# Delta-rule attention and MoE: the first two levels of the decayed key products formed in one product, with new orders on all engines

**Profiler page.** The page is one execution under the profiler, slowest core; times in us unless marked ns, Lnnn a source line. Parts: engine busy times, 40 slices in busy tenths (PEclk is TensorE's granted clock), DMA queues, the critical chain, the costliest instruction groups (busy, mean ns, idle before and its releaser), DMA issues.

```text
span 649.0 us, 25701 instructions; the slowest of 8 cores (633.8 to 649.0 us)
## 1 busy us (share of the span) xinstructions
PE 563.3 (87%) x10712; PEld 460.2 (71%) x10712; DVE 468.1 (72%) x1117; ACT 401.1 (62%) x943; POOL 265.8 (41%) x351
## 2 busy tenths in 40 slices
PE   1758889898999998989898989899988989889996
PEld 1646767676777876767776766678776778778885
DVE  4568686868697768786876968677687964686676
ACT  2567476767686757576767575757576655354452
POOL 6243543535354434343444544344253324223441
PEclk9868598979899899889798989897879998889999
DMA  8011010101010101010101010101000001111430
GB/s 232 29 34 35 4 36 2 36 3 36 2 38 3 37 2 37 3 36 3 36 3 37 2 36 3 36 3 36 3 4 2 4 6 49 36 62 54 126 97 33
DMA packets 8882, 20.65 MB, mean 32 GB/s; under 512 B 1088, under 2 KB 4416, under 8 KB 8768
## 3 DMA queue, kind: packets, MB, share of 16 engines
q1 hardware_dynamic: 8768, 19.01, 9.7%
HBM read 17.96 MB, written 1.05 MB: 29 GB/s over the span
## 4 chain that ended last, share of the span: by engine, by line
PE 57%; ACT 15%; DVE 13%; issue 11%; POOL 1%; DMA 1%; POOLq 0%; DVEq 0%; ACTq 0%
PE bank L1598 8%; PE bank L1451 7%; PE bank L1452 6%; PE bank L1453 6%; PE bank L1760 5%; PE bank L1700 4%; DVE kq L963 3%; PE bank L1675 3%; ACT junk L665 2%; PE bank L1731 2%; PE bank L1708 2%; ACT L479 2%; PE bank L1512 2%; PE bank L1716 2%; ACT kqr L555 2%
## 5 line engine op out<-in xcount | busy, mean ns | idle before, releaser
L336 POOL TENSOR_TENSOR kl<-kl,tot 128x256 f32<-128x256 f32 x96 | 65.0, 677 | 155.8 <-PE bank L1598 155.8
L1598 PE MATMUL bank<-kq,kl 128*32 128x32 f32 (+1 forms) x2304 | 82.3, 219 | 12.0 <-DVE kq L963 8.9
L1598 PEld LDWEIGHTS bank<-kq,kl 128*32 128x32 f32 (+1 forms) x2304 | 69.8, 131 | 26.2 <-issue 12.5
L963 DVE TENSOR_TENSOR kq<-kq,tot 128x512 f32<-128x512 f32 x96 | 84.7, 882 | 2.7 <-PE bank L1598 2.7
L1451 PE MATMUL bank<-xhi,whi 128*128 128x512 f32 x168 | 80.7, 480 | 3.1 <-DVE xall L1127 2.1
L1452 PE MATMUL bank<-xlo,whi 128*128 128x512 f32 x168 | 69.0, 411 | 0.0
L1453 PE MATMUL bank<-xhi,wlo 128*128 128x512 f32 x168 | 68.5, 408 | 0.0
L314 POOL TENSOR_TENSOR wlo<-wraw,whi 128x768 fp32r<-128x768 f32 x18 | 34.1, 1899 | 41.4 <-ACT whi L704 41.4
L1451 PEld LDWEIGHTS bank<-xhi,whi 128*128 128x128 f32 x168 | 33.5, 200 | 17.4 <-issue 10.5
L350 POOL TENSOR_TENSOR tot<-a 128x256 f32<-128x256 f32 x16 | 9.8, 613 | 77.2 <-ACT a L543 77.2
L1760 PE MATMUL bank<-wo_sb,ogT 128*128 128x256 f32 x128 | 35.9, 406 | 5.8 <-ACT ogT L672 5.8
(11 more groups left out here) (204 smaller groups left out, 1643.9 us busy)
## 6 DMA issues: line engine op xcount, KB each, us to landing
par<-params_dram SPq DMA_DIRECT2D x16, 519.0 KB, 3.7
wraw<-ffn_dram SPq DMA_DIRECT2D x18, 384.0 KB, 3.1
xall<-x_dram SPq DMA_DIRECT2D x2, 512.0 KB, 7.7
wo_sb<-wo_dram SPq DMA_DIRECT2D x1, 1024.0 KB, 10.6
out_dram<-xall SPq DMA_DIRECT2D x2, 512.0 KB, 2.9
wfa_sb<-wfa_dram SPq DMA_DIRECT2D x1, 128.0 KB, 3.6
wga_sb<-wga_dram SPq DMA_DIRECT2D x1, 128.0 KB, 3.3
wb_sb<-wb_dram SPq DMA_DIRECT2D x1, 8.0 KB, 3.1
```

What stands on the lines that cost most here:

```text
L336: pool.tensor_tensor(halves(kl[:, :], w)[:, :, 0, :], src, totr.broadcast_to([P, SEQ // (2 * w), w]), ALU.mult).then_inc(s["kl_ready"], 1)
L963: dve.tensor_tensor(view, view, totl.unsqueeze(1).broadcast_to([P, 2, m, w]), ALU.mult).then_inc(s["kq_ready"], 1)
L1598: ins = pe.matmul(dst, left[:, n * P + at:n * P + at + size], right[:, :, runs, :], start=True, stop=True)
```

**Timings so far.**

- median of 3 runs: 647.23 us (645.66 to 650.61)
- the profiled execution: 650.48 us; span of its slowest core 649.0 us
- spans of the 8 cores: 633.8 to 649.0 us, granted clock 0.892 to 0.919
- TensorE busy: 563.3 us, 87% of the span
- VectorE, ScalarE, GpSimd busy: 468.1 (72%), 401.1 (62%), 265.8 us (41%)
- chain that ended last: PE 57%, ACT 15%, DVE 13%, issue 11%

**Computes.**

```python
q = silu(conv4(x @ Wq.T)); k = silu(conv4(x @ Wk.T)); v = silu(conv4(x @ Wv.T))
q = scale**2 * rmsn(q);    k = scale * rmsn(k)
g = -exp(A_log) * softplus(x @ Wfa.T @ Wfb.T + dt_bias)      # decay, per channel
beta = sigmoid(x @ Wb.T)
def step(S, (q_t, k_t, v_t, g_t, b_t)):                       # over 512 tokens
    S = S * exp(g_t)[..., None]
    delta = b_t[..., None] * (v_t - k_t @ S)
    S = S + k_t[..., None] * delta[:, :, None, :]
    return S, q_t @ S
out = rmsn(o) * o_norm_w * sigmoid(x @ Wga.T @ Wgb.T);  x = x + out @ Wo.T
# then: x = x + sum over the top 2 experts and the shared one of silu(x@wg)*(x@wu) @ wd
```

**Modification.**

- Level 0 is no product of its own any more. `kq` becomes twice as wide: beside the decayed columns it holds plain ones (`odd_copy`, ScalarE). The product of level 1 takes both, 64 columns for each 32 tokens, with `kl` decayed to the end of its pair as its rows; the results of levels 0 and 1 are read from two parts of the bank. `kq_init` now also does the first update, in two instructions with runs of two elements, the second of them from the pairs' totals; there are 6 products and 6 `kq_update` a head, instead of 7 and 7. `kl_update(j, 0)` no longer waits for a product.
- Level 5 is formed from row blocks of 32 (8 products of 32 rows and 64 columns a head, instead of 4 of 128 rows and 128 columns).
- `project_f` is three fp32r products of a high and a low part instead of one fp32 product; the high and low parts of the parameters are 896 instead of 768 columns wide, and the factor `faT` is kept as two tensors.
- The first half of `project_out` goes to the bank of the outputs instead of the bank of the q projection, and drops its wait on `f_read`.
- The orders of all engines are new: `step(i)`, now used for heads 3 and later, a prologue written out for heads 0 to 2, and the end.

```diff
             def kl_update(j, l):
                 w = 1 << l
-                pool.wait_ge(s["lvl_mm"], LEVELS * j + l + 1)
                 if l == 0:
                     after(pool, s["kt_mm"], j)
                     pool.wait_ge(s["silu_done"], 3 * j + 2)
-                    src = halves(kqr[j % 2][:, 0:SEQ], w)[:, :, 0, :]
...
+                    pool.wait_ge(s["decay_done"], j + 1)
+                    pool.tensor_tensor(every_other(kl[:, :], 0), every_other(kqr[j % 2][:, 0:SEQ], 0),
+                                       every_other(a[j % 2][:, :], 1), ALU.mult).then_inc(s["kl_ready"], 1)
+                    return
+                pool.wait_ge(s["lvl_mm"], PRODS * j + l)
...
+            def odd_copy(j):
+                after(act, s["lvl_mm"], PRODS * (j - 3) + 1)
+                act.wait_ge(s["silu_done"], 3 * j + 2)
+                dst = kq[j % 3][:, :].rearrange("p (g z m f) -> p g z m f", g=2, z=2, f=4)[:, :, 0, :, 2:4]
+                src = kqr[j % 2][:, :].rearrange("p (g m a b) -> p g m a b", g=2, a=2, b=2)[:, :, :, :, 1]
+                act.activation(dst, src, ACT.Copy).then_inc(s["odd_ok"], 1)
...
             def kq_init(j):
...
-                dve.tensor_tensor(kq[j % 3][:, :].rearrange("p (g c) -> p g c", g=2),
-                                  kqr[j % 2][:, :].rearrange("p (g c) -> p g c", g=2),
-                                  a[j % 2][:, :].unsqueeze(1).broadcast_to([P, 2, SEQ]), ALU.mult
-                                  ).then_inc(s["kq_start"], 1)
+                dst = both_decayed(j).rearrange("p g (m a b) -> p g m a b", a=2, b=2)
+                src = kqr[j % 2][:, :].rearrange("p (g m a b) -> p g m a b", g=2, a=2, b=2)
+                dve.tensor_tensor(dst[:, :, :, :, 0], src[:, :, :, :, 0],
+                                  every_other(a[j % 2][:, :], 0).unsqueeze(1).broadcast_to([P, 2, SEQ // 4, 2]), ALU.mult)
+                dve.wait_ge(s["tot_step"], (LEVELS - 1) * j + 1)
+                dve.tensor_tensor(dst[:, :, :, :, 1], src[:, :, :, :, 1],
+                                  tot_view(j % 2, 1).rearrange("p (m a) -> p m a", a=2).unsqueeze(1
+                                  ).broadcast_to([P, 2, SEQ // 4, 2]), ALU.mult).then_inc(s["kq_start"], 1)
...
             def project_f(j):
...
-                pe.matmul(b_q[:, :], par[j % 2][:, FB:FB + P], faT[j // HEADS][:, :], start=True, stop=True
-                          ).then_inc(s["f_mm"], 1)
+                three_products(b_q[:, :], whi[j % 2][:, FB:FB + P], wlo[j % 2][:, FB:FB + P], fahiT[j // HEADS][:, :],
+                               faloT[j // HEADS][:, :], True, True).then_inc(s["f_mm"], 1)
...
             def level(j, l):
...
+                if l == 1:
+                    right = kq[j % 3][:, :].rearrange("p (z m f) -> p z m f", z=4, f=4)[:, :, :, 2:4]
+                    for n in range(NCH):
+                        for at in range(0, P, QUAD):
+                            fours = slice((n * P + at) // 4, (n * P + at + QUAD) // 4)
+                            dst = to[at:at + QUAD, 0:2 * P].rearrange("p (z n c) -> p z n c", z=4, c=QHALF)[:, :, n, :]
+                            ins = pe.matmul(dst, left[:, n * P + at:n * P + at + QUAD], right[:, :, fours, :],
+                                            start=True, stop=True)
+                    ins.then_inc(s["lvl_mm"], 1)
+                    return
-                size = QUAD if l < LOW else P
-                cols = size // 2
+                size = QUAD if l <= LOW else P
+                cols = QHALF if l < LOW else size if l == LOW else HALF
                 for n in range(NCH):
-                    for at in range(0, P, size):
+                    for at in range(0, P, QUAD if l < LOW else HALF if l == LOW else P):
...
             def out_banks(j):
-                return (bank[0], bank[1]) if j < LAST else (bank[6], bank[7])
+                return (bank[7], bank[1]) if j < LAST else (bank[7], bank[6])
...
             def step(i):                       # TensorE, its part around the levels of head i-1
...
-                level(i - 1, 0)
                 l_times_t(i - 2, 6)
-                turn_k(i - 2)
+                project(i, 0, 0)
                 t_times_x(i - 2, 6)
                 turn_og(i - 3)
                 level(i - 1, 1)
+                solve(i - 2, 0)
                 project_out(i - 3, 0)
-                solve(i - 2, 0)
                 project_out(i - 3, 1)
-                project(i, 0, 0)
                 project(i, 0, 1)
-                state_update(i - 2, 0)
+                square(i - 1)
                 project(i, 1, 0)
-                square(i - 1)
                 project(i, 1, 1)
                 level(i - 1, 2)
+                project(i, 2, 0)
                 series(i - 1)
...
```

More of the change, by code:

```diff
@@ L26 @@
 LEVELS = 7
+PRODS = LEVELS - 1
 LOW = 5
@@ L767, in _ @@
             exp_table()
-            for i in range(NHEAD):
+            exp_table()
+            tap0(0, 0)
+            parameters_high(1)
+            decay(0)
+            tap0(0, 1)
+            softplus_abs(1)
+            softplus_exp(1)
+            ln_table()
+            softplus_ln(1)
+            softplus_max(1)
+            silu_tanh_table()
+            tap0(0, 2)
+            silu(0, 0)
+            stage_exp(1)
+            tap0(1, 0)
+            silu(0, 1)
+            silu(0, 2)
+            odd_copy(0)
+            gate(0)
+            k_copy(0)
+            tap0(1, 1)
+            parameters_high(2)
+            stage_exp(0)
+            exp_table()
+            tap0(1, 2)
+            decay(1)
+            softplus_abs(2)
+            softplus_exp(2)
+            x_evict(0, 2)
+            ln_table()
+            softplus_ln(2)
+            silu_tanh_table()
+            high_level_5(0)
+            softplus_max(2)
+            silu(1, 0)
+            x_evict(0, 3)
+            high_level_6(0)
+            silu(1, 1)
+            tap0(2, 0)
+            gate(1)
+            x_evict(0, 4)
+            turned_v(0)
+            stage_evict(0)
+            parameters_high(3)
+            silu(1, 2)
+            turned_k(0)
+            exp_table()
+            k_copy(1)
+            x_evict(0, 5)
+            decay(2)
+            tap0(2, 1)
+            odd_copy(1)
+            t_evict(0, 5)
+            t64_diagonal(0)
+            tap0(2, 2)
+            softplus_abs(3)
+            softplus_exp(3)
+            x_evict(0, 6)
+            t_evict(0, 6)
+            softplus_max(3)
+            at_blocks(0)
+            w_evict(0, 0)
+            ln_table()
+            x_evict(1, 2)
+            softplus_ln(3)
+            silu_tanh_table()
+            stage_evict(1)
+            for i in range(3, NHEAD):
                 step(i)
-            w_evict(LAST - 2, 1)
+            weights_high(0)
             silu(LAST, 0)
@@ L1308, in _ @@
             beta_scale(0)
[L1309 to L1321 removed]
+            conv(0, 0, 1)
+            conv(0, 0, 2)
@@ new lines, in _ @@
+            conv(0, 0, 3)
+            conv(0, 1, 1)
+            conv(0, 1, 2)
+            conv(0, 1, 3)
+            softplus_one(1)
+            softplus_rest(1)
+            stage_low(0)
+            conv(0, 2, 1)
+            conv(0, 2, 2)
+            conv(0, 2, 3)
+            conv(1, 0, 1)
+            kq_init(0)
+            gram_diagonal(0)
+            conv(1, 0, 2)
+            low_evict(0, 0)
+            kq_update(0, 1)
+            gram_sums(0)
+            low_evict(0, 1)
+            scales(0)
@@ new lines, in _ @@
+            kq_update(0, 2)
+            stage_late(1)
+            l_times_d(0)
+            conv(1, 1, 1)
+            low_evict(0, 2)
+            turn_ld(0)
+            conv(1, 0, 3)
+            conv(1, 1, 2)
+            conv(1, 2, 1)
+            conv(1, 1, 3)
+            one_less_ld(0)
+            conv(1, 2, 2)
+            one_more_square(0)
+            low_evict(0, 3)
+            softplus_one(2)
+            kq_update(0, 3)
+            t_of_fours(0)
+            t_turn(0, 1)
+            softplus_rest(2)
@@ new lines, in _ @@
+            kq_update(0, 4)
+            conv(1, 2, 3)
+            t_update(0, 2)
+            kq_update(0, 5)
+            low_evict(0, 4)
+            t_turn(0, 2)
+            t_update(0, 3)
+            conv(2, 0, 1)
+            t_turn(0, 3)
+            kq_init(1)
+            conv(2, 0, 2)
+            conv(2, 0, 3)
+            gram_diagonal(1)
+            t_update(0, 4)
+            t_turn(0, 4)
+            conv(2, 1, 1)
+            conv(2, 1, 2)
+            kq_update(0, 6)
+            gram_sums(1)
@@ new lines, in _ @@
+            low_evict(1, 0)
+            conv(2, 1, 3)
+            scales(1)
+            low_evict(1, 1)
+            l_times_d(1)
+            conv(2, 2, 1)
+            turn_ld(1)
+            conv(2, 2, 2)
+            kq_update(1, 1)
+            one_more_square(1)
+            one_less_ld(1)
+            stage_low(1)
+            kq_update(1, 2)
+            low_evict(1, 2)
```

(133 more changed lines are left out.)

546 lines of the change are left out of this document (288 added, 258 removed).

**Forecast.** TensorE was taken to set the pace while the heads run. Savings of 16 us (products), 4 (kq waits) and 5 (prologue), less 3 for new waits, made 22 us, so 625 us, with 608 to 644 holding it 8 times in 10.

**After the run.** The edit cost 2.4% of the run time.

| | before | after |
|---|---|---|
| median of 4 runs | 646.44 us (645.65 to 650.61) | 667.99 us (659.95 to 690.59) |
| ratio, 95% interval | | 1.0241 (1.0132 to 1.035) |
| profiled execution, its slowest core's span | 650.48, 649.0 us | 670.16, 668.7 us |
| TensorE busy | 563.3 us (87%) | 573.5 us (86%) |
| mean granted clock of the cores | 0.908 | 0.877 |

The change makes the kernel 2.4% slower. Some executions of every kernel here are some per cent slower at a lower clock on the cores of a die, and the profiled one after is among them (its cores span 662.1 us in the mean, against 655.1 us at a clock of 0.887 in two others), so the ratios, and the mean spans and mean clocks given beside them, are of executions without that.

A forecast was written before the change was run, and what follows sets the result against it.

The forecast's parts named there:

- TensorE sets the pace, so what it no longer computes counts nearly in full: While the heads run, TensorE is busy 63.4 of 70 us at clock 0.88; 14 us less work counts as some 16.
- About 0.9 us a head saved: 0.4 in project_f, 0.5 in level 5, nothing in the merged levels: TensorE's changed products, per head: about 0.9 us less work, 14 us in 16 heads; the merged levels save little.
- The shorter chain returns half of the 8.9 us that TensorE waited for kq: Chain between product and kq_update: the merge removes one round, giving back 4 us of TensorE's waits for kq.
- 5 us from the written-out prologue: Start of the kernel, where TensorE is busy 17.1 us in 60 to 80 us at clock 0.55: 5 us saved.
- New orders may cost 3 us in new waits: New orders of the engines: they can open new waits, for which 3 us were taken back from the saving.
- The way to a slower kernel: level 1 has to wait for four engines at once, 2 us a head: Level 1's inputs meet: 2 us idle per head adds 32 us, giving 657 us; chance of over 1% slower 0.07.

**Why the prediction was wrong.**

**Main cause.** The change took less work from TensorE than I reckoned (6.5 us in the traces, where 14 at full clock were forecast), and gave more than all of it back in two ways: TensorE stood longer at half clock, and it stood idle longer. In the profiled executions, means of the 8 cores, that is work -6.5 us, low clock +15.0, idle +12.9, which makes the +21.4 of their spans (640.7 to 662.1); over two other executions of the changed kernel the mean span is 655.1 us, so the growth is rather 14 us, with a clock of 0.887 in place of 0.877. Most of it lies in the end of the heads, whose new order takes 76.0 us against 61.5. With the end alone put back in the old order it took 67.4 us, and the kernel's ratio to before was 1.0149 in place of 1.0241.

Point by point:

- *TensorE sets the pace, so what it no longer computes counts nearly in full.* This is the step that failed. It took the granted clock of 0.88 as a given and turned 14 us of work into 16 us of time. The clock is no constant here: it moves with what TensorE does. In the kernel before with the narrow level 5 alone, 5.4 us of work went away, the idle time stayed about the same, the low clock cost 7.8 us more, and the kernel took 1.0% longer (ratio 1.0047 to 1.016). And with 15 us of useless full-array products added to the changed kernel, the clock rose from 0.887 to 0.925, and the ratio to before was 1.0206; with 32 us added, the clock rose to 0.944, and the ratio was 1.0198, where it is 1.0241 (1.0132 to 1.035) without them. So removed work need not come back as time, and added work need not cost any. It is no rule without exception: with the wide level 5 back in the changed kernel, its 8.5 us of work counted in full and the clock stayed (0.886).
- *About 0.9 us a head saved: 0.4 in project_f, 0.5 in level 5, nothing in the merged levels.* Too much, and here it was the size of a term that was wrong. I read the cost of a group from its duration, which holds the pipeline's tail (1.10 us for project_f), where the step from its start to the next group's is what counts. By that measure project_f costs about 0.9 us before and 0.88 after, level 5 falls from 0.89 to 0.57 us, and the two merged levels fall from 0.78 to 0.60. That is 0.5 us a head, 8 us in all; the traces give 6.5 for the whole change, and 8.8 for its products in the orders of before.
- *The shorter chain returns half of the 8.9 us that TensorE waited for kq.* True of that row: 4.7 us are left. But it is not the path's time: other waits took its place, 11.7 us ahead of `turn_v` for VectorE's conv, and 7.8 us ahead of the first projection for the residual stream. Nor did VectorE's part of that chain get shorter: ahead of level 1 `kq_init` and the first update took 1226 and 694 ns in the median before, and the two parts of the new `kq_init` take 686 and 1336. With the wait ahead of `turn_v` filled by 5 useless products a head, it fell from 11.1 to 1.4 us in the mean of the cores, and yet the idle time of that kernel did not fall (94.4 us). Most of what came in its place is no wait for VectorE: TensorE stood still for up to 4.2 us at a time in the middle of groups of `t_times_x`, where nothing in the program makes it wait. Such stops came to 9.7 us, against 3.9 without the products. With 11 useless products a head they are 0.4 us, and the idle time is 85.9 in place of 95.0.
- *5 us from the written-out prologue.* It gave none: the q of head 3 is evicted 1.4 us later than before (113.2 us against 111.8).
- *New orders may cost 3 us in new waits.* Far too small. Idle time grew by 12.9 us, about half of it (5.5 us before, 11.5 after) in the end of the heads, and the low clock costs some 9 us more there too, behind waits such as one of 1.76 us for the residual of the state. That the end's length is due to its order is shown by the old order of the end (67.4 us in place of 76.0); what keeps it above the 61.5 of before is open.
- *The way to a slower kernel: level 1 has to wait for four engines at once, 2 us a head.* The outcome was on that side, but not for that reason. Ahead of level 1 TensorE stood idle for 5.0 us in all 16 heads together on the slowest core (1.3 for kq, 1.2 for kl, 2.5 with no engine named), where 32 were feared.

That the new orders are the whole cause was my first theory, and it fell: the new products in the orders of before gave a ratio of 1.0247, the same as the whole change, with 11 us more lost to the clock and 13 us more idle. But it is another loss of the same size. There the end of the heads took 63.2 us, near the 61.5 of before, and the stretch from head 3 to head 15 took 394.3 us against 382.1. 5.5 us of this are project_f, which in the old order stands too early for GpSimd's larger split of the parameters: on the slowest core it starts 0.10 us behind the end of that split in 14 of 16 heads. So that kernel does not show that the products cause what the changed kernel loses. A theory that the narrow level 5 holds the clock down in the changed kernel fell as well: with level 5 put back there, the clock stayed at 0.886 and the kernel got 8 us slower in the mean span, with 8.5 us more work.

The Trainium skill, "TensorE: Matmul & The Clock Gate", section "What's actually happening", has it that "the default state is throttled, and activity releases the throttle". The runs with useless products agree (0.887 to 0.944). The same page, section "HAM oscillation — how this bites in real kernels", blames long idle gaps between bursts of products. Here the longest wait around the fall in mid run was 1.28 us, and the clock then stayed at half for 13.6 us in which TensorE was busy for 12.70, in small products for the most part; so for this kernel the measurement decides, and a fall needs no long gap.

Open: which of the merged levels and project_f brings the rest of the clock loss and idle time in the old orders (those two were not run apart); whether the clock falls for the waits or for the narrow products in that stretch, since the useless products changed both at once; what the stops in the middle of a group are; and why the narrow level 5 costs clock in one order and not in the other.

**What to carry to other kernels.**

On TensorE, count the low clock as a cost that depends on the mix: where a stretch of small products already falls to half clock, removing or narrowing a product there may save little or nothing, so it has to be tried on the chip. Before crediting a saving, read a group's cost from start to next start, not from its duration. An order that looks tighter in one place moves the waits; measure the phases (start, steady heads, end) apart, since here the end alone grew by 14.5 us, and since two kernels with the same total lost it in different phases. Before a wait with no engine named is put down to a dependency, see whether it stands in the middle of a group, where nothing is waited for.

**What the runs showed of the hardware.**

- At half clock not all products take twice as long. A group of 32 products of 32x32 goes from 0.44 to 0.62 us, one of two 128-wide products from 0.39 to 0.80. So half of the busy time at low clock is too high a price for it; in all eight kernels the low clock added some 0.4 of the time that TensorE was busy at it.
- 32 us of useless full-array products a run changed the time of the slowest core by nothing measurable (ratios 1.0241 without and 1.0198 with them, each known to about 1%), and took the clock between 80 and 500 us of the slowest core from 0.87 to 0.97.
- TensorE can stand still in the middle of a group of like products with no releaser and nothing to wait for, here for up to 4.2 us. Such stops of over 0.6 us come to between 0.4 us (11 useless products) and 10.5 us (before) a run, in the mean of the cores; what brings them on was not tried.
- Three fp32r products of 512 columns took as long (0.88 us) as the one fp32 product that they replace.
- Two VectorE instructions of the same size, the two parts of `kq_init`, took 686 and 1336 ns in the median. They differ in one operand, the decays or the pairs' totals, in which elements they take, and in what runs beside them on GpSimd; which of these it is was not tried.
